# Expert rows of a ViT mixture-of-experts layer, added to the result in DRAM by serial accumulating scatters

### What is the reference?

```python
xf = layernorm(h).reshape(-1, 192)
combine = gw[:, :, None] * ew          # (tokens, 4, 8), 8 of 32 are not zero
for g in range(4):
    hid = gelu(einsum('nd,edm->enm', xf, W1[g]) + b1[g][:, None, :])
    o = einsum('enm,emd->end', hid, W2[g]) + b2[g][:, None, :]
    y = y + einsum('end,ne->nd', o, combine[:, g, :])
return h + y
```

### Which lines change?

`picks_dram` (6,272 rows and spare ones) becomes `acc_dram` (784 rows and 256 spare ones). Residual and second biases (`base_sum`) are computed ahead of the loop and stored to it, and each tile's scatter adds its rows there. A token occurs at most once in a tile but in several tiles, so each scatter first waits until the one before it has landed. Behind the loop one DMA copies `acc_dram` to the output. The table's order within a token (`order`, `restart`), the loads of picks and the final sums are gone. Core of the diff:

```diff
-        picks_dram = nc.dram_tensor("picks_dram", [PICKS * TOKENS + 2 * SLOTS, DIM], F32, kind="Internal").ap()
+        acc_dram = nc.dram_tensor("acc_dram", [TOKENS + 2 * SLOTS, DIM], F32, kind="Internal").ap()
...
@@ sync
             load_w1(1, 1)
             load_w2(1, 1)
+            for p in range(NC // 2):
+                sp.wait_ge(base_sum_ready, p + 1)
+                sp.dma_start(acc_dram[2 * p * TC:(2 * p + 2) * TC, :].rearrange("(a t) d -> t a d", a=2),
+                             total[:, 2 * p:2 * p + 2]).then_inc(acc_ready, 16)
             sp.wait_ge(mm1_done, 2)
             load_w1(2, 0)
...
-                                for g in range(NC // 2):
-                                    load_picks((j % 2) * (NC // 2) + g, 0)
...
-            for g in (*range(OWN_SUMS, NC), *range(OWN_SUMS)):
-                load_picks(g, 1)
-            out_v = out.rearrange("b s d -> (b s) d")
-            for g in range(NC):
-                sp.wait_ge(out_ready, g + 1)
-                sp.dma_start(out_v[g * TC:(g + 1) * TC, :], total[:, g]).then_inc(stored, 16)
-            sp.wait_ge(stored, 16 * NC)
+            rows = NC * TC // 16
+            sp.dma_start(out.rearrange("b s d -> (b s) d").rearrange("(a r) d -> a (r d)", r=rows),
+                         acc_dram[0:TOKENS, :].rearrange("(a r) d -> a (r d)", r=rows)).then_inc(stored, 16)
+            sp.wait_ge(stored, 16)
@@ tensor
             up(0, range(4))
+
+            pe.wait_ge(comb_ready, 1)
+            for g in range(NC):
+                last = pe.transpose(ps[0:ALL_E, 6 + g // 4, (g % 4) * TC:(g % 4 + 1) * TC],
+                                    comb[:, g].rearrange("p g e -> p (g e)"), ident[0:TC, 0:TC])
+            last.then_inc(combt_done, 1)
+
+            def base_sum(p):
+
+                bank = (3, 6, 7, 3)[p]
+                if p == 3:
+                    pe.wait_ge(base_sum_ready, 1)
+                for g in (2 * p, 2 * p + 1):
+                    o = ps[0:TC, bank, (g % 2) * DIM:(g % 2 + 1) * DIM]
+                    mm(o, ident[0:TC, 0:TC], h[:, g], True, False)
+                    last = mm(o, comb_t[:, g * TC:(g + 1) * TC], b2_sb[:], False, True)
+                last.then_inc(base_sum_done, 1)
+
             make_list(0, 0)
+            pe.wait_ge(combt_ready, 2)
...
+            base_sum(0)
+            base_sum(1)
             pe.wait_ge(fetch_ready, 1)
             make_list(1, 1)
             up(0, range(4, MC))
+            base_sum(2)
+            base_sum(3)
             pe.wait_ge(list_read, 1)
             make_list(2, 0)
             pe.wait_ge(fetch_ready, 2)
             pe.wait_ge(xg_ready[1], 16)
             turn(1)
+            pe.wait_ge(base_sum_ready, NC // 2)
...
@@ scalar
             act.wait_ge(table_ready, 1)
+            act.wait_ge(combt_done, 1)
+            for a in range(2):
+                act.copy(comb_t[0:ALL_E, a * HALF:(a + 1) * HALF], ps[0:ALL_E, 6 + a, 0:HALF]).then_inc(combt_ready, 1)
+            for p in range(NC // 2):
+                act.wait_ge(base_sum_done, p + 1)
+                act.copy(total[:, 2 * p:2 * p + 2].rearrange("p a d -> p (a d)"), ps[0:TC, (3, 6, 7, 3)[p], 0:2 * DIM]).then_inc(base_sum_ready, 1)
             gelu(0, 0)
...
@@ gpsimd
             gather(0)
             pool.wait_ge(table_ready, 1)
+            pool.wait_ge(acc_ready, 16 * (NC // 2))
...
                             pool.wait_ge(o_ready, t + 3)
+                            pool.wait_ge(o_free[ring_pos(j, 1, 2)], q * (8 * STEP) + 16 * ((j + 1) // 2 + 1))
                             hold()
-                            pool.indirect_dma_start(picks_dram, bass.IndirectOffsetOnAxis(store[:, r:r + 1], 0),
-                                                    o_sb[:, u], None).then_inc(o_free[u], 16)
+                            pool.indirect_dma_start(acc_dram, bass.IndirectOffsetOnAxis(store[:, r:r + 1], 0),
+                                                    o_sb[:, u], None, compute_op=ALU.add).then_inc(o_free[u], 16)
...
@@ vector
-            link(dve.tensor_tensor_scan(order[:], c("restart", TC), sel[:, 0:NC * ALL_E], 0.0, ALU.add, ALU.add))
-            link(dve.tensor_copy(part[3], order[:].rearrange(by_chunk, e=ALL_E)))
...
-                wait_small(done, dve.scalar_tensor_tensor(out=store_f[:, u, 0:1], in0=l[:, 3:4], scalar=float(TOKENS), in1=fetch_f[:, u:u + 1],
-                                                          op0=ALU.mult, op1=ALU.add), 1)
-                wait_small(done, dve.scalar_tensor_tensor(out=store_f[:, u, 1:2], in0=l[:, 2:3], scalar=spare, in1=store_f[:, u, 0:1],
-                                                          op0=ALU.mult, op1=ALU.subtract), 2)
-                wait_small(done, dve.tensor_scalar(store[:, r:r + 1], store_f[:, u, 1:2], -1.0, spare, ALU.mult, ALU.add), 3)
+                wait_small(done, dve.scalar_tensor_tensor(out=store_f[:, u:u + 1], in0=fetch_f[:, u:u + 1], scalar=spare, in1=l[:, 2:3],
+                                                          op0=ALU.subtract, op1=ALU.mult), 1)
+                wait_small(done, dve.tensor_scalar(store[:, r:r + 1], store_f[:, u:u + 1], 1.0, spare, ALU.mult, ALU.add), 2)
```

More of the change, by code:

```diff
@@ L43 @@
 NB = NC // RB
-PE_SUMS = TOP_E - 1
-OWN_SUMS = 6
 RW = GROUPS + ALL_E
@@ L52 @@
               token=NC * 3, tie_e=EXPERTS * EXPERTS, tie_g=GROUPS * GROUPS, steps=MAX_STEPS, pairs=TILES // 2,
-              tile=1, spare=2, restart=NC * ALL_E, first=TABLE, eps=1, ones=128)
+              tile=1, spare=2, first=TABLE, eps=1, ones=128)
 AT, _at = {}, 0
@@ L97, in constants @@
     put("tile", np.arange(128)[:, None])
-    put("spare", PICKS * TOKENS + np.arange(128)[:, None] + SLOTS * np.arange(2)[None, :])
-    put("restart", np.broadcast_to(np.where(np.arange(NC * ALL_E) % ALL_E == 0, -PICKS, 0) * (np.arange(NC * ALL_E) > 0), (128, NC * ALL_E)))
+    put("spare", TOKENS + np.arange(128)[:, None] + SLOTS * np.arange(2)[None, :])
     put("first", np.broadcast_to(SLOTS * np.arange(TABLE), (128, TABLE)))
@@ L210, in vit_moe_program @@
         rest = sb("rest", [TC, NC, ALL_E])
-        sel = sb("sel", [TC, 1 + NC * ALL_E])
+        sel = sb("sel", [TC, NC * ALL_E])
         sel_bf = sb("sel_bf", [TC, NC * ALL_E], BF16)
-        order = sb("order", [TC, NC * ALL_E])
         comb = sb("comb", [TC, NC, GROUPS, EXPERTS])
@@ L234, in vit_moe_program @@
         fetch = sb("fetch", [SLOTS, 2], I32)
-        store_f = sb("store_f", [SLOTS, 2, 2])
+        store_f = sb("store_f", [SLOTS, 2])
         store = sb("store", [SLOTS, RING], I32)
@@ L242, in vit_moe_program @@
         o_sb = sb("o_sb", [SLOTS, 2, DIM])
-        picks = sb("picks", [TC, NC, PICKS, DIM])
         total = sb("total", [TC, NC, DIM])
@@ L298, in vit_moe_program @@
         first_place, first_list, list_read = sem("first_place"), sem("first_list"), sem("list_read")
-        tiles_over, pool_turns = sem("tiles_over"), sem("pool_turns")
+        pool_turns = sem("pool_turns")
         mm1_done, ht_ready, mm2_done, o_ready = (sem(n) for n in ("mm1_done", "ht_ready", "mm2_done", "o_ready"))
-        base_sum_done, picks_summed, pool_summed, out_ready, stored = (sem(n) for n in (
-            "base_sum_done", "picks_summed", "pool_summed", "out_ready", "stored"))
-        picks_ready = [sem(f"picks_ready{part}") for part in range(2)]
+        base_sum_done, base_sum_ready, acc_ready, stored = (sem(n) for n in (
+            "base_sum_done", "base_sum_ready", "acc_ready", "stored"))
         def cut(copy, ch):
@@ L371, in load_w2 @@
                 sp.dma_start(ew2_sb[u][:], ew2_v[bass.ds(e, 1)].rearrange("a p k n -> p (a k) n")).then_inc(ew2_ready[u], 16)
[L373 to L377, removed]
             sp.wait_ge(table_ready, 1)
@@ L397, in _ @@
                         with sp.If(start == last_pair):
-                            for u in range(2):
-                                sp.wait_ge(o_free[u], q * (8 * STEP) + 16 * pair)
                             for j in (2 * pair, 2 * pair + 1):
                                 t, u1, u2 = q * STEP + j, ring_pos(j, 3, 2), ring_pos(j, 2, 2)
-                                for g in range(NC // 2):
-                                    load_picks((j % 2) * (NC // 2) + g, 0)
                                 sp.wait_ge(mm1_done, t * 2 + 4)
@@ L770, in _ @@
             up(0, range(4))
-            make_list(0, 0)
+            pe.wait_ge(comb_ready, 1)
[12 more added lines that the diff above has]
+                last.then_inc(base_sum_done, 1)
+            make_list(0, 0)
+            pe.wait_ge(combt_ready, 2)
+            pe.wait_ge(b2_zero, 4)
+            pe.wait_ge(ld_b2, 16)
+            base_sum(0)
+            base_sum(1)
             pe.wait_ge(fetch_ready, 1)
@@ L799, in _ @@
                             down(u)
[L801 to L822, removed]
         @block.scalar
@@ L969, in _ @@
                                            scale=gate[:, ring_pos(j, 0, RING):ring_pos(j, 0, RING) + 1]).then_inc(o_ready, 1)
```

(26 more changed lines are left out.)

### What did one profiled run look like?

How to read it: one execution, slowest core, us unless ns; L and a number is a source line. 1 busy time by engine, 2 the same in 40 slices (tenths; PEclk the granted TensorE clock), 3 DMA queues, 4 the chain that set the end, 5 groups by cost and what they waited for, 6 DMA issues and landing times.

```text
span 671.7 us, 13811 instructions
## 1 busy us (share of the span) xinstructions
PE 555.3 (83%) x4094; PEld 493.9 (74%) x4094; DVE 381.4 (57%) x1161; ACT 196.1 (29%) x427; POOL 186.0 (28%) x203
## 2 busy tenths in 40 slices
PE   3078999979787626999999998999999999899782
PEld 1067658645454515999999998999999989899782
DVE  2035524568888697554666654666566555466417
ACT  0071222355876510222222222222222222122200
POOL 1006000233052221233333333333333333233302
PEclk9999999999999755998999998999999999899986
DMA  5670000000000013797989887999988888798961
GB/s 121 139 170 1 0 1 1 0 1 1 9 8 4 18 37 100 207 251 221 259 248 256 246 245 218 258 254 250 252 249 251 249 243 258 201 265 249 246 190 44
DMA packets 85969, 104.51 MB, mean 156 GB/s; under 512 B 6908, under 2 KB 69973, under 8 KB 85944
## 3 DMA queue, kind: packets, MB, share of 16 engines
q1 hardware_dynamic: 79368, 90.73, 48.8%
q0 software_dynamic: 6576, 13.48, 7.5%
HBM read 96.49 MB, written 7.69 MB: 155 GB/s over the span
## 4 chain that ended last, share of the span: by engine, by line
PE 45%; DMA 24%; DVE 15%; issue 8%; ACT 5%; SPq 1%; DVEq 0%; POOLq 0%
PE ps L437 41%; DMA xg<-xn_dram,fetch 19%; DMA pixels<-in_x_dram 4%; PE ps L741 2%; ACT vu_t L898 2%; DVE vu_t L1238 2%; DMA picks<-picks_dram 1%; DVE total L1511 1%; DVE e_sb L1254 1%; DVE e_max L1252 1%; DVE e_sb L1227 1%; DVE e_max L1225 1%; DVE hn L1115 1%; DVE list_sb L1446 1%; DVE fetch_f L1451 1%
## 5 line engine op out<-in xcount | busy, mean ns | idle before, releaser
L1042 POOL DMA_INDIRECT xg<-xn_dram,fetch x69 | 66.3, 961 | 152.7 <-DVE fetch L1453 101.5
L437 PE MATMUL ps<-xt,ew_even 96*128 96x128 f32 (+1 forms) x816 | 99.6, 279 | 1.6 <-DVE xt L1400 1.6
L437 PEld LDWEIGHTS ps<-xt,ew_even 96*128 96x128 f32 (+1 forms) x816 | 98.0, 195 | 2.1 <-DVE xt L1400 2.1
L1079 POOL DMA_INDIRECT picks_dram<-o_sb,store x66 | 65.8, 997 | 113.3 <-ACT o_sb L968 113.0
L437 PE MATMUL ps<-xt,ew_odd 96*128 96x128 f32 (+1 forms) x792 | 96.1, 278 | 0.8 <-DVE xt L1400 0.8
L437 PEld LDWEIGHTS ps<-xt,ew_odd 96*128 96x128 f32 (+1 forms) x792 | 95.1, 195 | 1.2 <-issue 1.2
L1440 DVE TENSOR_TENSOR place<-slot_rel,cst 98x1024 bf16<-98x1024 f32 x69 | 84.6, 1226 | 2.4
L968 ACT ACTIVATE o_sb<-ps,gate 128x192 f32<-128x192 f32 x66 | 27.8, 421 | 174.4 <-PE ps L437 174.4
L437 PE MATMUL ps<-ew_odd,ht 128*128 128x192 f32 x396 | 75.9, 345 | 0.0
L437 PE MATMUL ps<-ew_even,ht 128*128 128x192 f32 x396 | 71.6, 332 | 0.0
L950 ACT ACTIVATE ht<-ps 128x512 f32<-128x512 f32 x67 | 40.0, 597 | 106.0 <-PE ps L437 99.2
(11 more groups left out here) (226 smaller groups left out, 729.8 us busy)
## 6 DMA issues: line engine op xcount, KB each, us to landing
ew_even<-in_L_ffn_W_dram SPq DMA_DIRECT2D x67, 576.0 KB
ew_odd<-in_L_ffn_W_dram SPq DMA_DIRECT2D x66, 576.0 KB
picks<-picks_dram SPq DMA_DIRECT2D x16, 294.0 KB
pixels<-in_x_dram SPq DMA_DIRECT2D x16, 147.0 KB
w_sb<-in_L_tok_w_dram SPq DMA_DIRECT2D x3, 576.0 KB, 11.2
xg<-xn_dram,fetch POOLq DMA_INDIRECT x69
picks_dram<-o_sb,store POOLq DMA_INDIRECT x66
xn_dram<-hn SPq DMA_DIRECT2D x8, 73.5 KB
```

The lines of the kernel that those rows point to most:

```text
L437: return pe.matmul(o, lhs, rhs, start=start, stop=stop)
L1042: pool.indirect_dma_start(xg[:, u], None, xn_dram, bass.IndirectOffsetOnAxis(fetch[:, u:u + 1], 0)).then_inc(xg_ready[u], 16)
L1079: pool.indirect_dma_start(picks_dram, bass.IndirectOffsetOnAxis(store[:, r:r + 1], 0), o_sb[:, u], None).then_inc(o_free[u], 16)
```

### How fast was the old version?

| what | value |
|---|---|
| median of 3 runs | 688.01 us |
| the profiled execution | one further execution, its span 671.7 us |
| TensorE matmul busy | 555.3 us (83%) |
| VectorE / ScalarE / GpSimd busy | 381.4 / 196.1 / 186.0 us |
| granted TensorE clock, 240 to 272 us / 272 to 637 us | 0.55 / 0.99 |
| DMA share and rate, 272 to 637 us | 0.88, 246 GB/s |
| behind the loop: eight transposes of `comb` on TensorE | 0.83 us |
| behind the loop: residual and bias products of one pair of chunks, full clock | 0.49 + 0.49 us |
| behind the loop: both copies of `comb_t` on ScalarE | 0.85 us |
| routing: scan for `order`, and its cast | 0.68 + 0.74 us |

### Faster or slower?

New time over old: 1.0084, so slower.

The changed kernel takes 693.87 us (median of 20 runs, 687.62 to 704.44) against 687.87 us (median of 20, 681.49 to 705.77) for the kernel before: a ratio of 1.0084 with a 95% interval of 1.005 to 1.0118, so a little slower. 668 to 742 us and a median of 708 had been forecast.

What follows compares the result with a forecast made beforehand. The loop was taken as bound by TensorE work, gathers and the weight stream; 688 - 19 - 1 - 1.4 + 4 + 39 = about 709 us, forecast 708 us, 668 to 742 us 8 times in 10.

Steps and rivals of the forecast that it cites:

- The ring: Expert loop: each accumulating scatter waits for the previous landing, 5.5 us loaded plus 0.8 us restart, 6.3 us per tile.
- The size of the loop's loss: Expert loop: 65 tiles each 0.6 us longer than the earlier 5.68 us, so 39 us added.
- The end: After the last scatter: 29.0 us becomes a landing (about 3.5 us) and one DRAM copy (about 6 us), 19 us less.
- The pick loads: Kernel end: loads that held up VectorE go away, 1 us less.
- The start: Ahead of the loop: transposes, residual and bias products and copies move there at granted clock 0.55, about 4 us net more.
- the scan and its cast: Routing, ahead of the loop: a scan and a cast go away, 1.4 us less.
- The other side: Expert loop: scatter lands within 4.9 us, serial order free; about 671 us, 2.5% faster; faster by over 2% given 0.30.

### Why the prediction had the direction and the mechanism, and missed the size

The main cause of the outcome: an accumulating scatter that must wait for the one before it forms a ring of 5.2 us landing (median) plus 0.75 to 0.8 us to the next start, 6.0 us, where half of the tiles took 5.4 us or less before (5.7 to 5.9 us on average). The median tile of the changed kernel takes 6.1 us and the average one 6.19 us. With either the order between neighbouring tiles removed (two tables, additions kept) or the additions removed (plain writes, order kept) the kernel took 662.57 and 660.61 us instead of 693.87. By the ratios to the kernel before, 1.0084 with the ring and 0.9724 without, the ring costs 3.6%, 25 us (16 to 34 us by the ends of their intervals); by the medians, which were not taken side by side, 31. What it eats up is the gain of the rest: about 21 us at the end and 4 in the last tile, less about 7 at the start, 18 us (without the ring the ratio of 0.9724 is 19 us of 688). 25 less 18 leaves 7 us, and +6 us was measured.

- The ring. The prediction said that landing time plus 0.8 us would set the tile: 5.5 + 0.8 = 6.3 us. Measured were a median landing of 5.2 us, so a ring of 6.0 us, and 6.19 us per tile; of 66 scatters 52 waited for the one before, 13 for the eviction of a late product. This step held, with a landing 0.3 us shorter than estimated. That it needs both parts was shown by removing each: with additions into two tables, or with serial plain writes, the price is gone, and serial plain writes waited for their forerunner in 13 of 66 cases.
- The size of the loop's loss, the step that failed. The prediction put it at 65 x 0.6 = 39 us, by taking 5.68 us per tile from a profiled execution with a span of 671.7 us and adding the difference to a timed median of 688 us. Those two do not belong together: profiled once more, the kernel before had a span of 690.7 us and 5.94 us per tile, all but 1.6 us of the difference within the loop. Against that the loop grew by 16.2 us (whether this one execution was disturbed isn't known), against the fast trace that the prediction read by 33.6 us. Worked out from the timed median instead (a timed run is 1.8 us above its span, so (687.9 - 1.8 - 274 - 29)/65 = 5.89 us per tile, an estimate), the measured 6.19 us gives 65 x 0.3 = 19.5 us, half of the 39. The average also hides that the loss is not the same in every tile. The kernel before has a few turns in which TensorE's granted clock falls to the lower level for a part (mean of the turn under 0.9), 4 of 65 in the first trace and 7 in the second, of 8.5 and 8.8 us on average; its other turns take 5.5 and 5.6 us. In the changed kernel the other turns take 6.1 us, 0.5 to 0.6 us more, but its 6 turns with a lowered clock take only 7.3 us. The likely reason, which no run isolated, is that a turn that waits for the ring has room for slower products.
- The end. 19 us less was forecast, 21 us less was measured: the last scatter lands, is seen by SyncE 3.65 us after its start, and the copy is over 4.6 us after its issue (about 6 had been assumed). The pick loads were counted at 1 us. The last tile of the kernel before, beside which they run, took 9.6 to 9.8 us (its granted clock fell to 0.50 for 2 us or more), the last one of the changed kernel and of its three variants 5.3, so 4.3 us went. That the pick loads caused all of it was not tested.
- The start. 4 us net were forecast, and 1.4 us less for the scan and its cast. Measured from `comb`, the last result of routing, to the first scatter it is 28.8 us instead of 22.1, so 6.8 us (29.0 us with serial plain writes, 28.8 with two tables and additions, 26.4 with two tables and plain writes). TensorE's granted clock is 0.60 between 240 and 282 us, and the products push back the second gather and the weights of tile 2. From the selected experts to `comb` only 0.4 us was saved (10.6 instead of 11.0), since VectorE then waits 1.0 us for TensorE's ranks.
- The other side. 671 us, 2.5% less, had been forecast for a ring that does not bind. Where it did not, the ratio to the kernel before was 0.9724 (two tables, additions) and 0.9738 (two tables, plain writes), so 669 and 670 of 688 us.
- Summed with these terms, the last tile being within the loop's 65: 688 + 19.5 - 21 + 7 = 693.5 us, against 693.9 measured. The term of the loop was itself worked out from the timed median, so the sum shows only that nothing large is left out.

The Trainium skill, DMA: Bandwidth & Descriptors, section Anatomy of one DMA, puts most of a transfer's fixed time into the confirmation that the write has landed, HBM being the slowest target. The traces do not split a landing in this way; they show that of the 3.65 us from the last scatter's start to SyncE's copy, on idle queues, 1.57 us are GpSimd's own share and 2.1 us come behind it. The Trainium skill, DMA: Bandwidth & Descriptors, section Rules for kernel authors, says that an accumulating DMA and another write of the same bytes must be separated by a semaphore wait, since nothing holds the bytes between its read and its write. No run here left that order out on one table; the runs with two tables kept it within each.

What stays open: how the loss per tile divides between the ring itself and the gathers that GpSimd issues late because it stands in front of a scatter. Waits of TensorE for gathers rose (43.3 us between 285 and 640 us, beside 25.1 with two tables and additions), but no run moved the gather ahead of the wait. Nor was it measured how much of the longer landing is the 0.58 us of extra descriptor work and how much the read of the old row.

### What carries over to other kernels?

Serial scatters cost nothing that could be seen here while landing time plus restart (5.0 to 5.9 us, plain) stayed near or below the time of a loop turn, and set it once they exceeded it (6.0 us, adding). Compare those two numbers first, and with the typical turn, not the average one. Splitting the target into two tables removed the ring, but the second table must then be cleared and added in at the end, which no run here measured. What replaces a final gather and sum is worth its whole tail (21 us here). Before adding a difference read from one trace to a timed median, check that the trace's span is near that median, and which stage holds the difference.

### What did the runs show of the hardware?

An accumulating indirect scatter of 128 rows of 768 bytes took GpSimd 1.58 us to issue against 1.00 us for the plain one, and 12,912 instead of 6,576 packets went through the software queue for all gathers and scatters. It landed after 5.2 us (median of the whole run; 3.5 at least, 6.8 at most), the plain one after about 4.2 to 5.1 us in the loop where it could be seen. With two tables the additions raised the DMA engines' busy share to 0.98 in the loop (285 to 640 us), at the same 242 GB/s and without loss of time, where serial plain writes had 0.87 at 241 GB/s:

```profile
285.00:640.00 355.00, 326.74 (x2848) 321.33 (x2848) 197.15 (x624) 86.96 (x186) 158.97 (x124) 0.99 0.98 242
```

```profile
285.00:640.00 355.00, 329.52 (x2851) 324.33 (x2850) 192.57 (x618) 86.79 (x186) 121.06 (x124) 0.98 0.87 241
```

The first line is the kernel with two tables and additions, the second the one with serial plain writes; after the busy times come granted clock, DMA share and GB/s. A busy share near one was no sign of a limit here. And the unchanged kernel's loop took 369 us in one execution and 386 in another, with 3 and 7 turns of over 8 us, in each of which the granted TensorE clock was at its lower level for a part (mean of the turn 0.79 to 0.83).
